# A language-model tower on one core: the exponential of the attention moved into the evacuation of the transposed logits, with a new timetable

## The chip, the cores and the metric

The kernel runs on one core of one Trainium2 chip. The metric is the device time of one execution in microseconds (us), lower is better. Engines are named as in the profile: PE is TensorE (matrix products and transposes; PEld is its loading of weights), DVE is VectorE, ACT is ScalarE, POOL is GpSimd, SP is SyncE, which here only starts transfers.

## The reference

128 sequences of 128 tokens, width 256, everything in fp32. An embedding with layer norm, one attention layer with 16 heads of width 16 and relative positions, and one gated feed-forward layer, each with a residual:

```python
h = layernorm(word[ids] + pos + type[types]) * gamma + beta
x = layernorm(h)
q, k, v = x @ Wq, x @ Wk, x @ Wv                     # 16 heads of 16
logits = (q k^T + q . Ek[rel] + k . Eq[rel] + Eq[rel] . Ek[rel]) * 16 ** -0.5
attn = softmax(logits)                                # over the keys
h = h + attn @ v + sum_m attn[l, m] * Ev[rel(l, m)]
x = layernorm(h); x_prev = x shifted by one token
h = h + sigmoid((mix of x, x_prev) @ Wr) * (relu((mix) @ Wk) ** 2 @ Wv)
```

`rel` is the clipped distance of two tokens, -64 to 64.

## The kernel before, in words

**Tiling.** The work is cut into 32 groups of four sequences (GB = 4). A group goes through some 50 kinds of steps; each kind occurs once, or up to 16 times (once per head, or once per eight token positions). One PSUM bank is 128x512 fp32, and nearly every step fills or empties one bank.

**The steps of one group, in the order of the data.** POOL gathers the words (`gather`, L453, four indirect transfers), DVE and POOL add, normalise and scale (`type` L686, `stats0`, `root0`, `apply0`, `gamma`, `beta`, `stats1`, `root1`, `apply1`). PE transposes (`turn1` L859), then multiplies for k and q (`k`, `q`); ACT and DVE split each product into three bf16 parts in turn (`k_first` on ACT, `k_left` on DVE, `k_second` on ACT, `k_third` on DVE, the same for q), and SP carries the parts through DRAM into `ks` and `qs`. PE computes the two relative terms, 16 steps each: `relq` (L886) into `rq`, `relk` (L901) into `rk`. ACT or DVE copies each of these 32 banks out; `RQ_ON_SCALAR` and `RK_ON_SCALAR` (L110, L111) say which are ACT's.

**The attention, head by head (u = 0 to 15).** `logits` on PE (L913): q k^T of four sequences and a transpose of `rk` added onto it, in one bank out of three (`LOGIT_BANK`). `logits` on DVE (L748): adds `rq`, writes the sum to `rq` and its row maximum to `mx`, four instructions. `centre` on POOL (L485): subtracts the maximum in place. `exp` on ACT (L565): the exponential of two heads in place, eight times a group. `probT` on PE (L927): four transposes into bank 4 or 5. `prob_out` on ACT (L570): the copy of that bank into `pt5`, which lies in the memory of `rk`. After every fourth head PE runs `weigh` (L935: probabilities times v and a column of ones for the row sums), ACT copies (`weigh_out`), PE transposes (`turn`), DVE copies (`turn_out`).

**After the attention.** `weigh_rel` on PE (L960) for the relative values; its result goes through DRAM into `orel` (SP, L401). `combine` on DVE (L772) adds `orel` and divides by the row sums, `residual` on POOL (L493) adds `h`, then `stats2` (L787, DVE, waits for `residual`), `root2` (POOL), `apply2` (DVE), `turn2` (PE), `turn2_out` and `scale_k` (ACT), `mix_r` and `mix_k` (DVE), `gate`, `key`, `value` (PE) with `gate_out`, `key_out`, `square` (ACT) and `value_out` (DVE), and `store` (SP).

**What sets the order.** `TIMETABLE` (L48) gives each kind of step a time of its first occurrence, a spacing and a count; a group starts LEN = 30 units after the one before. L299 sorts all steps of all groups by that time, and each engine issues its own steps in that order, each behind its semaphore waits. Within an engine nothing overtakes. Steps of three neighbouring groups are mixed: while group g is in its attention, group g+1 makes its k and q, group g-1 its feed-forward part, and group g+2 is gathered. The units are not microseconds; only the order counts. The banks a step uses are fixed by `bank_of` (L267), and a step on PE waits until the bank's last user was copied out.

Of the kernel before, what the change touches and what calls it, by code (L numbers as in the profile page):

```python
# [25 lines left out]
ACT = mybir.ActivationFunctionType  # L26
# [3 lines left out]
H, HD = 16, 16  # L30
R = 64
GB = 4
# [13 lines left out]
LOGIT_BANK = (1, 2, 3)  # L46
LEN = 30
TIMETABLE = dict(  # L48
    fetch=(-52.0, 0, 1),
    gather=(-50.7, 0.1, 4),  # L50
    position=(-45.9, 0, 1),
    type=(-44.6, 0, 1),
    stats0=(-34.6, 0, 1),
    root0=(-38.4, 0, 1),
    apply0=(-34.3, 0, 1),
    gamma=(-37.6, 0, 1),
    beta=(-28.5, 0, 1),
    stats1=(-28.9, 0, 1),
    root1=(-26.1, 0, 1),
    apply1=(-28.9, 0, 1),  # L60
    turn1=(-23.0, 1.9, 2),
    turn1_out=(-21.3, 0.6, 2),
    k=(-20.1, 0.2, 2),
    k_first=(-20.6, 2.0, 2),
    k_left=(-19.2, 0.7, 2),
    k_second=(-18.7, 0.2, 2),
    k_third=(-19.1, 2.6, 2),
    q=(-16.6, 2.6, 2),
    q_first=(-15.5, 1.9, 2),
    q_left=(-15.8, 2.0, 2),  # L70
    q_second=(-14.4, 1.8, 2),
    q_third=(-15.0, 2.4, 2),
    relq=(0.4, 0.2, 16),
    relk=(3.6, 0.1, 16),
    v=(4.3, 1.1, 2),
    v_out=(5.8, 1.4, 2),
    logits=(5.8, 1, 16),
    centre=(6.1, 1, 16),
    exp=(9.7, 2, 8),
    probT=(11.9, 1, 16),  # L80
    prob_out=(12.4, 1, 16),
    weigh=(16.0, 4, 4),
    weigh_out=(17.3, 4, 4),
    turn=(18.0, 4, 4),
    turn_out=(18.5, 4, 4),
    weigh_rel=(30.1, 0.7, 4),
    weigh_rel_out=(30.7, 0.4, 4),
    combine=(40.5, 0, 1),
    residual=(39.9, 0, 1),
    stats2=(41.7, 0, 1),  # L90
    root2=(44.2, 0, 1),
    apply2=(46.4, 0, 1),
    turn2=(48.5, 1.1, 2),
    turn2_out=(47.7, 1.7, 2),
    mix_r=(49.1, 0, 1),
    scale_k=(49.8, 0, 1),
    mix_k=(51.4, 0, 1),
    gate=(51.7, 0.2, 2),
    gate_out=(51.5, 1.2, 2),
    key=(52.7, 0.8, 2),  # L100
    key_out=(53.3, 1.3, 2),
    square=(53.7, 2.4, 2),
    value=(57.4, 0.8, 2),
    value_out=(60.4, 0.8, 2),
    store=(56.0, 0, 1))
PRODUCT_BANK = dict(turn1=(6, 0), k=(7, 6), q=(0, 7), v=(6, 7),
                    turn2=(6, 7), gate=(6, 7), key=(6, 7), value=(6, 7))
RK_BANK = (5, 1, 4, 0, 2, 3)
RQ_BANK = (0, 1, 3, 2)
RK_ON_SCALAR = (0, 2, 4, 5, 6, 7, 9, 10, 11, 15)  # L110
RQ_ON_SCALAR = (0, 1, 2, 3, 4, 7, 11, 12, 15)  # L111
SCALE = 1.0 / HD ** 0.5
LOWEST = -3.4028234e38
EPS_EMBED, EPS_NORM = 1e-12, 1e-5
# [2 lines left out]
def tower_kernel(nc, ids, types, word, pos, typ, gamma, beta, wq, wk, wv, eq, ek, ev,  # L117
                 wr_t, wk_t, wv_t, mu_r, mu_k, out):
    ctx = ExitStack()
    with ctx:  # L120
# [3 lines left out]
        def sem(name):  # L124
            return ctx.enter_context(nc.semaphore(name))
# [57 lines left out]
        ps = [ctx.enter_context(nc.psum_tensor(f"ps{i}", [P, 512], fp32)) for i in range(8)]  # L183
# [9 lines left out]
        rq3 = rq[:, :].rearrange("p (n m) -> p n m", m=S)  # L193
        pt5 = rk[:, :].rearrange("p (h x b y) -> p h x b y", x=S // 2, b=GB, y=2)
# [30 lines left out]
        empty = [sem(f"empty{i}") for i in range(8)]  # L225
# [17 lines left out]
        q_in = sem("q_in")  # L243
        k_in = sem("k_in")
        centred = sem("centred")
        exp_done = sem("exp_done")
        oav_out = sem("oav_out")
        orel_in = sem("orel_in")
        rden_ready = sem("rden_ready")
# [44 lines left out]
        def at(name, g, i):  # L294
# [5 lines left out]
                         key=lambda step: round(at(*step), 3))  # L300
        turn_no = {}
        used = [0] * 8
        for name, g, i in program:
            bank = bank_of(name, i)
# [198 lines left out]
        def _(act):  # L503
# [6 lines left out]
            def copy(dst, src):  # L510
                return nc.scalar.activation(dst, src, ACT.Copy)  # L511
# [50 lines left out]
                    copy(rk3[:, :, RC * c:RC * (c + 1)],  # L562
                         ps[bank][:, :].rearrange("p (l n) -> p n l", n=HB)).then_inc(empty[bank], 1)

            def exp(g, n):  # L565
                act.wait_ge(centred, H * g + 2 * n + 2)
                part = rq3[:, GB * 2 * n:GB * (2 * n + 2), :]
                nc.scalar.activation(part, part, ACT.Exp, scale=SCALE).then_inc(exp_done, 1)  # L568

            def prob_out(g, u):  # L570
                bank, n = place("probT", g, u)
                act.wait_ge(full[bank], n + 1)
                copy(pt5[:, u].rearrange("p x b y -> p b x y"),
                     ps[bank][:, :].rearrange("p (b x y) -> p b x y", b=GB, y=2)).then_inc(empty[bank], 1)

            def weigh_out(g, q):
                bank, n = place("weigh", g, q)
# [39 lines left out]
            def square(g, e):  # L617
# [4 lines left out]
                nc.scalar.activation(t, t, ACT.Square).then_inc(squared, 1)  # L622

            steps = dict(turn1_out=turn1_out, q_first=q_first, q_second=q_second, k_first=k_first, k_second=k_second,
                               v_out=v_out, relq=relq, relk=relk, exp=exp, prob_out=prob_out, weigh_out=weigh_out,
                               weigh_rel_out=weigh_rel_out, turn2_out=turn2_out, scale_k=scale_k, gate_out=gate_out, key_out=key_out, square=square)
            run(steps)

# [200 lines left out]
        def _(pe):  # L829
# [96 lines left out]

            def probT(g, u):  # L927
                bank, n = place("probT", g, u)
                pe.wait_ge(exp_done, H // 2 * g + u // 2 + 1)
                pe.wait_ge(empty[bank], n)  # L930
                for b in range(GB):
                    ins = transpose(ps[bank][:, b * S:(b + 1) * S], rq3[:, GB * u + b, :], start=True, stop=True)
                ins.then_inc(full[bank], 1)
# [59 lines left out]
            def value(g, i):  # L993
# [7 lines left out]
                              weigh=weigh, turn=turn, weigh_rel=weigh_rel, turn2=turn2, gate=gate, key=key,  # L1001
                              value=value)
# [38 lines left out]
```

## Time and profile before

| | |
|---|---|
| median of 3 runs (lowest to highest) | 2312.12 us (2310.61 to 2315.81) |
| profiled execution, its own time | 2311.46 us |
| its span in the trace | 2309.6 us |
| busy, share of the span: PE | 2129.9 us, 92% |
| PEld | 1736.6 us, 75% |
| DVE | 1648.2 us, 71% |
| ACT | 1432.4 us, 62% |
| POOL | 1130.7 us, 49% |
| mean granted clock of TensorE | 0.973 |

The busy time of PE comes from matmuls that overlap in the pipeline, so a row's length is more than the distance to the next row's start; distances from start to start are used for costs. A bracket at the end of a row of the timeline is the engine's idle time before it, with the instruction that ended it. A line number can be that of a helper: L511 is ACT's copy, L836 PE's transpose, L848 and L855 its products.

### The profile page before, as it was taken

To read this page: it belongs to the slowest core of one execution; us is meant where nothing else is said; L and a number is where in the kernel's file an instruction comes from. 1 tells how busy PE (TensorE), PEld (TensorE's weight loads), DVE (VectorE), ACT (ScalarE), POOL (GpSimd) and SP (SyncE) were. 2 spreads that over 40 slices of the span, in tenths; PEclk is the share of its full clock that TensorE was granted. 3 is DMA by queue.
4 is the path that set the end of the run, shared out by engine and by line. 5 is a ranking of instruction groups with operands and counts; after the bars stand their busy time and mean duration, and the time that the engine had idled before them with its cause. 6 is when DMAs were issued, how large, how long until landed. Compare 5 with 4: busy or idle time off the path is not lost.

```text
span 2309.6 us, 74184 instructions
## 1 busy us (share of the span) xinstructions
PE 2129.9 (92%) x29954; PEld 1736.6 (75%) x29954; DVE 1648.2 (71%) x6587; ACT 1432.4 (62%) x2403; POOL 1130.7 (49%) x969
## 2 busy tenths in 40 slices
PE   2899999999999999999999999999999999999995
PEld 0777877787877787877777777787877777877873
DVE  4676777776777786777776777776777776777762
ACT  3566676665666665666656676666666656676652
POOL 4454446554446554446544446554446554446330
PEclk9899999999999999999999999999999999999997
DMA  4543454543454543454543454543454543454511
GB/s 123 119 112 87 103 120 97 129 109 93 102 123 100 122 120 81 103 122 93 129 107 93 99 121 99 129 109 85 108 124 95 129 102 90 107 119 101 120 39 47
DMA packets 244991, 243.24 MB, mean 105 GB/s; under 512 B 156282, under 2 KB 224042, under 8 KB 232234
## 3 DMA queue, kind: packets, MB, share of 16 engines
q1 hardware_dynamic: 238506, 221.70, 41.4%
q0 software_dynamic: 6144, 16.79, 2.6%
q8 instruction: 239, 3.92, 0.7%
q14 instruction: 102, 0.84, 0.1%
HBM read 137.66 MB, written 100.68 MB: 103 GB/s over the span
## 4 chain that ended last, share of the span: by engine, by line
PE 62%; DVE 16%; POOL 14%; issue 6%; ACT 0%; DMA 0%; POOLq 0%; SPq 0%; DVEq 0%; ACTq 0%
PE ps L836 18%; PE ps L855 15%; PE ps L848 7%; PE ps L923 6%; POOL rows L460 6%; PE ps L909 5%; PE ps L947 5%; DVE rq L758 3%; POOL h L495 3%; POOL rq L490 3%; PE ps L969 2%; PE ps L897 2%; DVE bn L673 2%; DVE rq L738 2%; DVE rows L682 2%
## 5 line engine op out<-in xcount | busy, mean ns | idle before, releaser
L490 POOL TENSOR_TENSOR rq<-rq,mx 128x512 f32<-128x512 f32 x512 | 551.8, 1093 | 723.0 <-DVE mx L758 719.3
L923 PE MATMUL ps<-ks,qs 96*128 96x128 bf16 x2048 | 501.1, 282 | 56.1 <-DVE mx L758 56.1
L758 DVE CUSTOM_DVE_ANT_0 rq<-ps,rq 128x128 f32<-128x128 f32 x2048 | 463.2, 283 | 91.4 <-PE ps L836 91.0
L511 ACT ACTIVATE rk<-ps 128x512 f32<-128x512 f32 x832 | 482.1, 631 | 52.0 <-PE ps L909 31.3
L836 PE MATMUL ps<-ident,rk 128*128 128x128 f32 x2048 | 508.1, 298 | 0.0
L836 PEld LDWEIGHTS ps<-ident,rk 128*128 128x128 f32 x2048 | 300.4, 147 | 49.8 <-issue 19.6
L836 PE MATMUL ps<-ident,rq 128*128 128x128 f32 x2048 | 317.8, 282 | 1.0 <-ACT rk L511 0.8
L923 PEld LDWEIGHTS ps<-ks,qs 96*128 96x128 bf16 x2048 | 240.1, 117 | 93.2 <-DVE mx L758 63.4
L511 ACT ACTIVATE parts<-ps 128x512 bf16<-128x512 f32 x256 | 148.8, 594 | 243.8 <-DVE ps L715 139.0
L568 ACT ACTIVATE rq<-rq 128x1024 f32<-128x1024 f32 x256 | 270.1, 1055 | 47.0 <-POOL rq L490 47.0
L836 PEld LDWEIGHTS ps<-ident,rq 128*128 128x128 f32 x2048 | 254.1, 148 | 48.9 <-issue 40.5
L511 ACT ACTIVATE rq<-ps 128x512 f32<-128x512 f32 x288 | 165.1, 598 | 126.6 <-PE ps L897 120.5
L897 PE MATMUL ps<-ks,eqw 99*128 99x64 bf16 x4096 | 157.6, 194 | 35.7 <-DVE rq L738 21.0
L745 DVE COPY rk<-ps 128x512 f32<-128x512 f32 x192 | 123.9, 684 | 89.1 <-PE ps L909 89.1
L969 PE MATMUL ps<-rk,avt 128*16 128x64 f32 x8192 | 182.0, 244 | 4.6 <-issue 4.5
L897 PEld LDWEIGHTS ps<-ks,eqw 99*128 99x128 bf16 x4096 | 135.3, 98 | 62.1 <-DVE rq L738 30.3
L768 DVE COPY ot<-ps 128x272 f32<-128x272 f32 x128 | 56.1, 438 | 166.7 <-PE ps L836 166.7
L460 POOL DMA_INDIRECT rows<-in_word,idt x128 | 148.8, 1162 | 40.8 <-issue 40.1
L969 PEld LDWEIGHTS ps<-rk,avt 128*16 128x16 f32 x8192 | 153.8, 101 | 15.8 <-issue 11.0
L447 POOL TENSOR_SCALAR rstd<-mv 128x4 f32<-128x4 f32 x96 | 26.9, 280 | 283.2 <-DVE mv L677 283.2
L758 DVE DVE_READ_ACCUMULATOR2_ANT mx<- 128x1 f32 x2048 | 165.1, 81 | 0.4
L738 DVE COPY rq<-ps 128x512 f32<-128x512 f32 x224 | 142.6, 683 | 19.5 <-PE ps L897 18.7
(82 smaller groups left out, 3790.8 us busy)
## 6 DMA issues: line engine op xcount, KB each, us to landing
o_dram<-xrk SPq DMA_DIRECT2D x128, 256.0 KB, 4.8
k_dram<-parts SPq DMA_DIRECT2D x64, 384.0 KB, 2.8
ks<-k_dram SPq DMA_DIRECT2D x64, 384.0 KB, 5.5
q_dram<-parts SPq DMA_DIRECT2D x64, 384.0 KB, 6.7
qs<-q_dram SPq DMA_DIRECT2D x64, 384.0 KB, 5.2
ks<-k_dram SPq DMA_DIRECT2D x64, 256.0 KB, 7.0
qs<-q_dram SPq DMA_DIRECT2D x64, 256.0 KB, 6.3
orel<-o_dram SPq DMA_DIRECT2D x128, 128.0 KB, 2.6
```

The source lines that it names most:

```text
L460: gps.indirect_dma_start(rows[:, b * D:(b + 1) * D], None, word, bass.IndirectOffsetOnAxis(ap=idt[:, b:b + 1], axis=0)).then_inc(words_in, 16)
L490: gps.tensor_tensor(part, part, mx[:, GB * u:GB * (u + 1)].unsqueeze(2).broadcast_to([P, GB, S]), ALU.subtract).then_inc(centred, 1)
L511: return nc.scalar.activation(dst, src, ACT.Copy)
L568: nc.scalar.activation(part, part, ACT.Exp, scale=SCALE).then_inc(exp_done, 1)
L738: vec.tensor_copy(rq3[:, :, RC * c:RC * (c + 1)], ps[bank][:, :].rearrange("p (m n) -> p n m", n=HB)).then_inc(empty[bank], 1)
L758: ins = vec.tensor_tensor_reduce(out=rq3[:, n, :], in0=ps[bank][:, b * S:(b + 1) * S], in1=rq3[:, n, :], scale=1.0, scalar=LOWEST, op0=ALU ...
L836: return mm(dst, src, ident[:, :], is_transpose=True, **kw)
L848: ins = mm(dst[:, :], w[:, c * D + e * P:c * D + (e + 1) * P], src(c), start=c == 0, stop=c == CT - 1)
L855: ins = mm(dst[:, n * D:(n + 1) * D], src(c, 2 * i + n), w[:, c * D:(c + 1) * D], start=c == 0, stop=c == CT - 1)
L897: ins = mm(ps[bank][:, i * HB:(i + 1) * HB], eqw[0:KR1, S - 1 - m:TW - m], ks4[g % 2][0:KR1, :, m, :], start=True, stop=True)
L923: mm(dst, qs4[g % 2][0:KR, u, :, b], ks4[g % 2][0:KR, u, :, b], start=True, stop=False)
L969: ins = mm(ps[bank][32 * j:32 * j + HD, i * HB:(i + 1) * HB], avt[:, (S - 1 - l) * HD:(S - l) * HD], pt5[:, :, l // 2, :, l % 2], start=Tr ...
```

## The change

The step `exp` and its semaphore go. `probT` now transposes the centred logits and waits for `centre` itself, one head at a time; the step that empties its bank, now called `exp_out`, is the same ACT instruction with the exponential (and the scale) in place of the copy. `weigh`, `turn` and all other steps keep their code. `TIMETABLE` is set anew, so the order of the steps changes on every engine; which relq and relk banks ACT copies changes (from 19 to 20 of 32, relq 11 and relk 9), and so do the banks of relq and relk. What the new times change in the order of one group, as far as the prediction speaks of it:

| engine | before | after |
|---|---|---|
| PE | relk 0 to 7, v0, relk 8 to 15, v1, logits 0, 1, turn1 | v0, relk 0 to 15, v1, turn1, logits 0, 1, turn1 |
| PE | logits 0 to 4, k, logits 5, 6, then probT 0 | logits 0 to 2, k, logits 3, q (first half), logits 4, probT 0 |
| PE | probT 9, gate, probT 10, gate, turn, key, probT 11, key, probT 12 | probT 11, gate, gate, probT 12, weigh, key, probT 13, key |
| DVE | logits 0 to 4, combine, k_left0, logits 5, k_third0, k_left1, stats2, logits 6 | logits 0 to 2, combine, k_left0, k_third0, k_left1, logits 3 to 5, stats2, k_third1, logits 6 |
| DVE | q_third0, type, logits 10; stats0 behind turn_out1 | logits 12, type, stats0, logits 13 |
| DVE | relq copies 5, 6, 8, 9, 10, 13, 14 behind apply1 and value_out | relq copies 10, 12 to 15 behind apply1 and value_out |
| POOL | centre 0 to 3, gathers, residual, centre 4; root0 behind centre 15 | centre 0, 1, gathers, centre 2, residual, centre 3; root0 between centre 11 and 12 |
| ACT | prob_out 3, exp, q_first1, prob_out 4, weigh_out0, q_second1, prob_out 5, exp, turn2_out0 | q_second0, exp_out 3, weigh_out0, q_first1, exp_out 4, q_second1, turn2_out0, exp_out 5, 6, turn2_out1, exp_out 7 |

```diff
--- before.py
+++ after.py
@@ -46,69 +46,68 @@
 LOGIT_BANK = (1, 2, 3)
 LEN = 30
 TIMETABLE = dict(
-    fetch=(-52.0, 0, 1),
-    gather=(-50.7, 0.1, 4),
-    position=(-45.9, 0, 1),
-    type=(-44.6, 0, 1),
-    stats0=(-34.6, 0, 1),
-    root0=(-38.4, 0, 1),
-    apply0=(-34.3, 0, 1),
-    gamma=(-37.6, 0, 1),
-    beta=(-28.5, 0, 1),
-    stats1=(-28.9, 0, 1),
-    root1=(-26.1, 0, 1),
+    fetch=(-52.2, 0, 1),
+    gather=(-50.2, 0.1, 4),
+    position=(-43.6, 0, 1),
+    type=(-39.8, 0, 1),
+    stats0=(-39.8, 0, 1),
+    root0=(-40.5, 0, 1),
+    apply0=(-31.6, 0, 1),
+    gamma=(-30.0, 0, 1),
+    beta=(-26.2, 0, 1),
+    stats1=(-29.2, 0, 1),
+    root1=(-22.6, 0, 1),
     apply1=(-28.9, 0, 1),
-    turn1=(-23.0, 1.9, 2),
-    turn1_out=(-21.3, 0.6, 2),
-    k=(-20.1, 0.2, 2),
-    k_first=(-20.6, 2.0, 2),
-    k_left=(-19.2, 0.7, 2),
-    k_second=(-18.7, 0.2, 2),
-    k_third=(-19.1, 2.6, 2),
-    q=(-16.6, 2.6, 2),
-    q_first=(-15.5, 1.9, 2),
-    q_left=(-15.8, 2.0, 2),
-    q_second=(-14.4, 1.8, 2),
-    q_third=(-15.0, 2.4, 2),
-    relq=(0.4, 0.2, 16),
+    turn1=(-23.6, 3.0, 2),
+    turn1_out=(-23.0, 1.0, 2),
+    k=(-19.3, 0.1, 2),
+    k_first=(-17.8, 0.2, 2),
+    k_left=(-19.3, 0.1, 2),
+    k_second=(-17.8, 1.4, 2),
+    k_third=(-19.3, 3.1, 2),
+    q=(-19.0, 3.4, 2),
+    q_first=(-16.2, 2.4, 2),
+    q_left=(-15.8, 2.3, 2),
+    q_second=(-15.0, 2.0, 2),
+    q_third=(-15.5, 2.9, 2),
+    relq=(0.3, 0.15, 16),
     relk=(3.6, 0.1, 16),
-    v=(4.3, 1.1, 2),
-    v_out=(5.8, 1.4, 2),
-    logits=(5.8, 1, 16),
-    centre=(6.1, 1, 16),
-    exp=(9.7, 2, 8),
-    probT=(11.9, 1, 16),
-    prob_out=(12.4, 1, 16),
-    weigh=(16.0, 4, 4),
-    weigh_out=(17.3, 4, 4),
-    turn=(18.0, 4, 4),
-    turn_out=(18.5, 4, 4),
-    weigh_rel=(30.1, 0.7, 4),
-    weigh_rel_out=(30.7, 0.4, 4),
-    combine=(40.5, 0, 1),
-    residual=(39.9, 0, 1),
-    stats2=(41.7, 0, 1),
-    root2=(44.2, 0, 1),
-    apply2=(46.4, 0, 1),
-    turn2=(48.5, 1.1, 2),
-    turn2_out=(47.7, 1.7, 2),
-    mix_r=(49.1, 0, 1),
-    scale_k=(49.8, 0, 1),
-    mix_k=(51.4, 0, 1),
-    gate=(51.7, 0.2, 2),
-    gate_out=(51.5, 1.2, 2),
-    key=(52.7, 0.8, 2),
-    key_out=(53.3, 1.3, 2),
-    square=(53.7, 2.4, 2),
-    value=(57.4, 0.8, 2),
-    value_out=(60.4, 0.8, 2),
-    store=(56.0, 0, 1))
+    v=(3.0, 2.9, 2),
+    v_out=(6.2, 1.4, 2),
+    logits=(7.8, 1, 16),
+    centre=(8.2, 1, 16),
+    probT=(12.3, 1, 16),
+    exp_out=(12.6, 1, 16),
+    weigh=(16.4, 4, 4),
+    weigh_out=(15.7, 4, 4),
+    turn=(17.5, 4, 4),
+    turn_out=(18.6, 4, 4),
+    weigh_rel=(30.2, 0.6, 4),
+    weigh_rel_out=(30.1, 1.0, 4),
+    combine=(40.3, 0, 1),
+    residual=(40.4, 0, 1),
+    stats2=(42.9, 0, 1),
+    root2=(43.8, 0, 1),
+    apply2=(44.7, 0, 1),
+    turn2=(47.3, 1.3, 2),
+    turn2_out=(47.2, 1.7, 2),
+    mix_r=(49.2, 0, 1),
+    scale_k=(50.9, 0, 1),
+    mix_k=(51.0, 0, 1),
+    gate=(53.7, 0.4, 2),
+    gate_out=(52.3, 1.3, 2),
+    key=(55.2, 0.1, 2),
+    key_out=(53.7, 2.2, 2),
+    square=(54.8, 1.3, 2),
+    value=(58.2, 0.9, 2),
+    value_out=(59.8, 1.5, 2),
+    store=(52.5, 0, 1))
 PRODUCT_BANK = dict(turn1=(6, 0), k=(7, 6), q=(0, 7), v=(6, 7),
                     turn2=(6, 7), gate=(6, 7), key=(6, 7), value=(6, 7))
-RK_BANK = (5, 1, 4, 0, 2, 3)
-RQ_BANK = (0, 1, 3, 2)
-RK_ON_SCALAR = (0, 2, 4, 5, 6, 7, 9, 10, 11, 15)
-RQ_ON_SCALAR = (0, 1, 2, 3, 4, 7, 11, 12, 15)
+RK_BANK = (1, 2, 3, 4, 0, 5)
+RQ_BANK = (3, 2, 1, 0)
+RK_ON_SCALAR = (0, 1, 4, 5, 7, 9, 10, 14, 15)
+RQ_ON_SCALAR = (0, 1, 2, 3, 4, 5, 6, 7, 8, 9, 11)
 SCALE = 1.0 / HD ** 0.5
 LOWEST = -3.4028234e38
 EPS_EMBED, EPS_NORM = 1e-12, 1e-5
@@ -243,7 +242,6 @@
         q_in = sem("q_in")
         k_in = sem("k_in")
         centred = sem("centred")
-        exp_done = sem("exp_done")
         oav_out = sem("oav_out")
         orel_in = sem("orel_in")
         rden_ready = sem("rden_ready")
@@ -562,16 +560,12 @@
                     copy(rk3[:, :, RC * c:RC * (c + 1)],
                          ps[bank][:, :].rearrange("p (l n) -> p n l", n=HB)).then_inc(empty[bank], 1)
 
-            def exp(g, n):
-                act.wait_ge(centred, H * g + 2 * n + 2)
-                part = rq3[:, GB * 2 * n:GB * (2 * n + 2), :]
-                nc.scalar.activation(part, part, ACT.Exp, scale=SCALE).then_inc(exp_done, 1)
-
-            def prob_out(g, u):
+            def exp_out(g, u):
                 bank, n = place("probT", g, u)
                 act.wait_ge(full[bank], n + 1)
-                copy(pt5[:, u].rearrange("p x b y -> p b x y"),
-                     ps[bank][:, :].rearrange("p (b x y) -> p b x y", b=GB, y=2)).then_inc(empty[bank], 1)
+                nc.scalar.activation(pt5[:, u].rearrange("p x b y -> p b x y"),
+                                     ps[bank][:, :].rearrange("p (b x y) -> p b x y", b=GB, y=2),
+                                     ACT.Exp, scale=SCALE).then_inc(empty[bank], 1)
 
             def weigh_out(g, q):
                 bank, n = place("weigh", g, q)
@@ -622,7 +616,7 @@
                 nc.scalar.activation(t, t, ACT.Square).then_inc(squared, 1)
 
             steps = dict(turn1_out=turn1_out, q_first=q_first, q_second=q_second, k_first=k_first, k_second=k_second,
-                               v_out=v_out, relq=relq, relk=relk, exp=exp, prob_out=prob_out, weigh_out=weigh_out,
+                               v_out=v_out, relq=relq, relk=relk, exp_out=exp_out, weigh_out=weigh_out,
                                weigh_rel_out=weigh_rel_out, turn2_out=turn2_out, scale_k=scale_k, gate_out=gate_out, key_out=key_out, square=square)
             run(steps)
 
@@ -926,7 +920,7 @@
 
             def probT(g, u):
                 bank, n = place("probT", g, u)
-                pe.wait_ge(exp_done, H // 2 * g + u // 2 + 1)
+                pe.wait_ge(centred, H * g + u + 1)
                 pe.wait_ge(empty[bank], n)
                 for b in range(GB):
                     ins = transpose(ps[bank][:, b * S:(b + 1) * S], rq3[:, GB * u + b, :], start=True, stop=True)
```

## Rows read from the trace of the kernel before

**Rows 1.** Timeline of DVE at line 778, `combine` (start us, length us, ...)

```profile
215.00 1.89 DVE L778 TENSOR_TENSOR h<-ot,orel 128x1024 f32<-128x1024 f32 x1
...
2155.32 1.88 DVE L778 TENSOR_TENSOR h<-ot,orel 128x1024 f32<-128x1024 f32 x1
```

**Rows 2.** Who waited for whom, 157.7 to 2123.3 us: total, times, longest

```profile
PE ps L923 <- DVE mx L758: 49.6, 28, 3.1
...
PE ps L897 <- DVE rq L738: 15.8, 28, 0.9
...
ACT parts L511 <- DVE ps L715: 125.2, 104, 2.3
```

**Rows 3.** Timeline of PE within one group

```profile
1054.67 0.60 PE L836 MATMUL ps<-ident,rq 128*128 128x128 f32 x4
1056.91 0.29 PE L923 MATMUL ps<-ks,qs 96*128 96x128 bf16 x1 [1.64 <-DVE mx L758]
...
1061.44 1.12 PE L947 MATMUL ps<-rk,vx 128*17 128x128 f32 x32
1062.49 0.29 PE L923 MATMUL ps<-ks,qs 96*128 96x128 bf16 x1
...
1063.42 0.60 PE L836 MATMUL ps<-ident,rq 128*128 128x128 f32 x4
1063.86 0.28 PE L923 MATMUL ps<-ks,qs 96*128 96x128 bf16 x1
...
1067.08 0.66 PE L836 MATMUL ps<-ident,mrows 128*128 128x128 f32 x4 [1.27 <-DVE mrows L682]
```

**Rows 4.** Windows: stretch, length, busy PE, PEld, DVE, ACT, POOL, PEclk, DMA share, GB/s

```profile
1124.00:1131.90 7.90, 6.24 (x37) 4.24 (x39) 7.81 (x45) 4.30 (x7) 7.02 (x7) 0.78 0.50 124
```

**Rows 5.** Windows, DVE's stretch from logits 0 to logits 15

```profile
1040.80:1074.20 33.40, 30.49 (x263) 24.40 (x261) 30.62 (x158) 20.89 (x34) 26.22 (x23) 1.00 0.50 123
```

**Rows 6.** Groups by line and form, DVE, 1040.8 to 1074.2 us (busy, mean ns, idle before)

```profile
L758 DVE CUSTOM_DVE_ANT_0 rq<-ps,rq 128x128 f32<-128x128 f32 x64 | 14.4, 284 | 2.6 <-PE ps L836 2.6
...
L694 DVE SCALAR_TENSOR_TENSOR rows<-dtype_,tyf,rows 128x256 f32<-128x256 f32 x4 | 2.3, 646 | 0.1
...
L673 DVE BATCH_NORM_STATS2 bn<-h 128x6 f32<-128x256 f32 x4 | 1.4, 413 | 1.8 <-POOL h L495 1.8
...
L677 DVE BATCH_NORM_AGGREGATE mv<-bn 128x2 f32<-128x6 f32 x4 | 0.4, 160 | 0.0
```

**Rows 7.** Timeline of DVE, start of `combine` and what follows it

```profile
1046.09 0.55 DVE L776 RECIPROCAL rden<-ot 128x64 f32<-128x64 f32 x1
...
1049.61 0.69 DVE L715 TENSOR_TENSOR ps<-ps,parts 128x512 f32<-128x512 f32 x1
```

**Rows 8.** Timeline of POOL, first gathers of two groups, and a residual

```profile
906.59 2.32 POOL L460 DMA_INDIRECT rows<-in_word,idt  x1 [1.10 <-issue]
...
1046.17 1.11 POOL L460 DMA_INDIRECT rows<-in_word,idt  x1 [0.16 <-issue]
...
1051.79 2.36 POOL L495 TENSOR_TENSOR h<-h,hid 128x1024 f32<-128x1024 f32 x1
```

**Rows 9.** Timeline of DVE, `stats2` of the group gathered late

```profile
915.12 1.41 DVE L673 BATCH_NORM_STATS2 bn<-h 128x6 f32<-128x256 f32 x4 [3.28 <-POOL h L495]
```

**Rows 10.** Groups by line and form, whole span

```profile
L490 POOL TENSOR_TENSOR rq<-rq,mx 128x512 f32<-128x512 f32 x512 | 551.8, 1093 | 723.0 <-DVE mx L758 719.3
...
L511 ACT ACTIVATE rk<-ps 128x512 f32<-128x512 f32 x832 | 482.1, 631 | 52.0 <-PE ps L909 31.3 <-PE ps L836 19.9
...
L568 ACT ACTIVATE rq<-rq 128x1024 f32<-128x1024 f32 x256 | 270.1, 1055 | 47.0 <-POOL rq L490 47.0
...
L609 ACT ACTIVATE mrows<-ps 128x512 f32<-128x512 f32 x64 | 38.2, 597 | 21.1 <-PE ps L855 18.1
```

**Rows 11.** Groups by line, DVE, 40 to 56 us (prologue)

```profile
L694 DVE SCALAR_TENSOR_TENSOR rows<-dtype_,tyf,rows 128x256 f32<-128x256 f32 x4 | 1.7, 478 | 0.0
```

**Rows 12.** Timeline of PE, relq of the first group

```profile
66.91 3.43 PE L897 MATMUL ps<-ks,eqw 99*128 99x64 bf16 x56 [4.58 <-DVE rq L738]
```

## The prediction, made before the changed kernel was run

> **What bounds the kernel now.** I read the page's shares first, then the steady period, then the waits by length, then TensorE's order of instructions in one period, and last what DVE, POOL and ACT do where TensorE waits. TensorE has by far the largest share there, which alone does not say that it is the bound in each stage. The addition in `combine` returns after 28 groups 1940.3 us later [rows 1], so a group takes 69.3 us. The reader is to see that TensorE's waits inside a period are few, and that they end with DVE, never with ACT: 49.6 us in 28 groups at the logits and 15.8 us at relq [rows 2]. One period shows them in place [rows 3]. The four transposes that start at 1054.67 need 0.44 us to the next start (as from 1063.42 to 1063.86), yet the next logits step starts 2.24 us later: 1.80 us lost (1.64 shown as idle). Before turn2 1.27 us is shown idle, about 1.4 from start to start; at relq it is 15.8/28 = 0.56, counted as 0.6. Together 3.8 us of a period. In the groups without the wait before turn2 the same 1.4 goes another way: after the wait at the logits the granted clock of 7.9 us is 0.78 [rows 4], between its two levels, 1.2 and 2.4 GHz, and 0.22 x 7.9 = 1.7 us. So TensorE's own work fills about 65.5 of 69.3 us.
>
> The cause of the 1.80 lies two engines away. DVE stands 1.8 us in `stats2` until POOL has added the residual [rows 6], and the reductions of the logits, which empty TensorE's PSUM banks, are queued behind it. POOL adds the residual at 1051.79, straight behind four gathers that began at 1046.17 [rows 8], so they hold it for 5.62 us. How tight this is shows at 906.59: a gather that took 2.32 us delays DVE's `stats2`, whose wait is then 3.28 instead of 1.8 [rows 8, 9]; that group's wait on TensorE is 3.1, the longest [rows 2].
>
> **The exponential.** Removed: 256 activations of 1055 ns [rows 10], 8.4 us of ACT a group, and the hop through ACT between centring and transposing. Added: the exponential in the copies out of PSUM. The trace has no exponential from PSUM; the copy into the same tile takes 631 ns, and another function from PSUM, the tanh, 597 [rows 10]. Half an old exponential is 528 ns. So the new one lies between 0 and 0.1 us from the copy on either side; I take 631, the row with the same output pattern. 512 of them at 0.1 would be 51 us of ACT, but 1.6 us a group against 8.4 removed cannot make ACT the bound. As TensorE waits for no ACT instruction in a period, the removal itself buys nothing on the path; it buys room for another order.
>
> **The evacuations.** ACT takes 20 instead of 19 of the 32 per group, one more of 0.6. At relq ACT now takes ten of the first eleven, so that TensorE no longer waits there for DVE, which stands in `apply1` and `value_out`: the 0.6 goes. The relk steps lose the v product that stood in their middle. ACT's nine copies and DVE's seven run side by side, with six banks of lead. Bounds: 0, and the 0.6 that relq, which has four banks, loses now; I take 0.2, nearer to 0 for the two banks more. That the first logits step needs all of them emptied costs nothing, because v1 and a turn1 stand between; without that cover the last copies, some 1.3 us, would be waited for.
>
> **The order around the logits.** Time T runs from TensorE's first logits step, by PE's start-to-start times: 0.93 a logits step, 0.44 four transposes, 1.05 a weigh [rows 3]. The vector engine's list must be walked, since everything else hangs on it. `combine` (3.5, [rows 7]) moves ahead of logits 3: logits 0 to 2 are reduced by T+4.5, combined by 8.0. Then k_left0 and k_third0 stand side by side and DVE waits between them for ACT's second part, a copy of 0.6 and two hand-overs, about 0.8; k_left1 ends at 10.6, logits 3 to 5 at 13.1. On POOL the gathers move ahead of centre2: centre1 ends at 4.4, gathers 10.2, centre2 11.2, residual 13.6. So stats2 waits 0.5 instead of 1.8, and TensorE has meanwhile the emptied banks of logits 3 to 5: the 1.80 goes. With apply2 done at 20.7, before TensorE asks for it at about 21.2, the 1.4 before turn2 goes as well. **Late next**, four places, with DVE's stretch walked on:
> - q_left0 ends at 17.5, and ACT's q_second0 waits for it with exp_out3 queued behind; exp_out3 ends 18.6 to 18.7, and weigh0, due at 17.9, starts 0.9 late. That such waits of ACT are real shows in its 125.2 us behind left-overs [rows 2], which cost nothing so far.
> - q_left1 is behind logits 8 and ends at 23.0; behind ACT's q_second1 stand turn2_out0 (two activations) and exp_out5, ending 25.2; probT7, due 24.8, is 0.5 late.
> - turn2_out1 stands ahead of exp_out7: weigh1 0.3 late.
> - `type` and `stats0` now both lie ahead of logits 13, and POOL's root0, which waits for stats0, ahead of centre12. DVE's busy time from logits 0 to 15 was 30.6 [rows 5]; less three of the 16 reductions (14.4/16 each, 2.7) and plus stats0 (1.4 and 0.4, all [rows 6]) it is 29.7. With 1.4 until the first reduction and 3.1 of waits (0.8 twice, 0.5 at the residual, 1.0 where it comes upon TensorE and ACT) stats0 ends at 34.2. root0 and the centring of 1.1 us [rows 10] put the end of centre12 at 36.8. TensorE comes to probT12 at 36.4: 0.5 late.
> These are 2.2 us, with relk 2.4 to 2.5. Each is bounded by 0 (the queue came earlier) and by about twice itself, since four to six hand-overs of 0.1 to 0.2 us lie in each; I take the middle.
>
> POOL's gathers also wait for the token numbers, fetched by SP behind the `orel` loads; they are worked to land near T+1.4, three microseconds before they are needed, so I count nothing, and put the loss of that cover among the rivals. SP's store and partial outputs keep their order. Prologue: TensorE's wait of 4.58 us for a relq copy on DVE [rows 12] comes only after 14 steps instead of nine, so about 2 us less. The tail behind the last group's weigh_rel has the same instructions in the same order: 0.
>
> What hides `type` is in question. It takes 646 ns an instruction in the stretch [rows 6] and 478 in the prologue [rows 11], where POOL was idle. In the changed order POOL mostly stands waiting then, which would make `type` 4 x 0.17 = 0.7 us shorter; I keep 646, as centre11 ends only just before.
> The Trainium skill, "SBUF — State Buffer", section "SBUF: two separate sides", says that a VectorE instruction with two SBUF inputs and a reading GpSimd instruction exclude each other for a whole instruction. By that rule `type` would be at its short time, the last wait would go and the sum would be 0.5 x 31 = 17 us lower, about 2247; the rows show a longer instruction, though by a part of a POOL instruction of 1.1 us and not a whole one.
>
> **Sum.** The profiled execution took 2311.46 us, span 2309.6, 0.7 below the median of the runs. Gone: 3.8 x 31 = 118, two long waits of 1.4 each = 3, prologue 2. Added: 2.45 x 31 = 76. 2311.5 - 123 + 76 = 2264 us.
>
> **Rivals.**
> 1. TensorE becomes the whole bound: the new waits are covered, as ACT has lost a third of its work in that stretch. For it: the gate products now stand ahead of probT12 and give DVE time. Against it: DVE's stretch is nearly as long as TensorE's. 2311.5 - 123 = 2188; with a quarter of the waits left, 2207. Chance 0.25.
> 2. Slower by the gathers: where SP's fetch lands late, or a gather is as long as the one at 906.59 more often, POOL's residual, DVE's stats2 and all later reductions shift by as much, as that group shows. DVE's list has no slack of its own any more behind stats2. It decides once gathers start 1.4 us later than T+4.4 (new waits 2.45 + 1.4 = 3.8); 3 us late gives 1.6 x 31 = 50 more, 2361. For it: gathers start two microseconds earlier in the group than now. Against: the fetch is a transfer of 2 KB with 3 us in hand. Chance 0.14.
> 3. The change does nothing to the time: the exponential was beside the path, and the waits only change places, 3.8 for 3.8: 2312, chance 0.06.
>
> **How the numbers follow.** The forecast has 0.55, spread over new waits of 1.1 to 3.6 us a group, 2222 to 2300. Faster by over 0.2% (4.6 us, about what a measurement of this kernel can tell from no change) are forecast and rival 1: 0.80; within 0.2%, 0.06; slower 0.14. The range 2200 to 2318 leaves out the lowest part of rival 1 (0.07) and most of rival 2 (0.12).
>
> **What would show it.** Right: a group of about 67.9 us; no idle time of TensorE behind DVE's reductions in the middle of the logits; none at relq; DVE's wait for the residual under 1 us; small waits of TensorE behind ACT's copies of probabilities and behind POOL's centring; exponentials from PSUM near 0.63 us; a granted clock at the higher level throughout the logits. Wrong: TensorE idle 2 us or more at one place, above all with DVE behind POOL's residual; or waits at relk or before turn2 that add up to those removed.

## The result, and the profile after

| | before | after |
|---|---|---|
| median | 2311.85 us (4 runs beside the changed kernel) | 2279.93 us (4 runs, 2277.57 to 2282.53) |
| ratio, 95% interval | | 0.9865 (0.9847 to 0.9883) |
| span in the trace | 2309.6 us | 2275.7 us |
| busy: PE, DVE, ACT, POOL | 92%, 71%, 62%, 49% | 93%, 71%, 53%, 50% |
| mean granted clock of TensorE | 0.973 | 0.985 |

The change is worth 31.9 us; 47 were forecast. The page of the changed kernel, its busy shares and two groups (line, busy us, mean ns, idle before):

```profile
PE 2113.1 (93%) x29954; PEld 1729.8 (76%) x29954; DVE 1612.0 (71%) x6555; ACT 1198.7 (53%) x2179; POOL 1131.4 (50%) x969
...
L917 PE MATMUL ps<-ks,qs 96*128 96x128 bf16 x2048 | 499.8, 281 | 2.6 <-DVE mx L752 2.6
L566 ACT ACTIVATE rk<-ps 128x512 f32<-128x512 f32 x512 | 319.2, 646 | 61.7 <-PE ps L830 61.0
```

The exponential out of PSUM takes 646 ns, 15 more than the copy it replaces [rows 10]; ACT is busy 234 us less in all. TensorE stands idle behind DVE's reductions at the logits once, for 2.6 us, in the whole run; it was 49.6 us in 28 groups [rows 2].

The waits of the changed kernel, 160 to 2120 us (total, times, longest):

```profile
PE ps L941 <- DVE ot L762: 31.4, 29, 1.2
PE ps L941 <- DVE parts L714: 29.4, 28, 2.2
PE ps L830 <- DVE parts L714: 4.8, 22, 0.2
...
DVE bn L667 <- POOL h L493: 20.3, 28, 1.8
```

These answer to [rows 2]. The waits at the logits and at relq behind DVE are no longer in the list. DVE's wait for the residual was 1.8 in the group of [rows 6] and 0.7 on the mean here. In their place `weigh` (L941) waits twice a group. A plain group shows where, TensorE's timeline:

```profile
973.35 1.12 PE L941 MATMUL ps<-rk,vx 128*17 128x128 f32 x32 [0.74 <-DVE parts L714]
...
978.40 0.63 PE L830 MATMUL ps<-ident,mrows 128*128 128x128 f32 x4 [0.23 <-DVE parts L714]
...
992.76 1.11 PE L941 MATMUL ps<-rk,vx 128*17 128x128 f32 x32 [1.18 <-DVE ot L762]
```

0.74 at weigh0, 0.23 before the second half of turn2, 1.18 at weigh2. By the measure of the prediction, from start to start (the transposes before them start at 972.01, 977.57 and 990.93 and need 0.44), they cost 0.90, 0.39 and 1.39. `weigh` and `turn` use bank 0 for every u, and so does the first half of q. weigh0 therefore waits until DVE's q_third0 has emptied that bank, weigh2 until DVE's second `turn_out` has; that one stands behind `type`, `stats0`, logits 13, mix_k and logits 14.

The period, DVE's timeline at `combine` (L772), 28 groups apart, answers to [rows 1]:

```profile
208.44 1.86 DVE L772 TENSOR_TENSOR h<-ot,orel 128x1024 f32<-128x1024 f32 x1
...
2120.99 2.56 DVE L772 TENSOR_TENSOR h<-ot,orel 128x1024 f32<-128x1024 f32 x1
```

(2120.99 - 208.44)/28 = 68.3 us, against 69.3. Groups in which TensorE has no idle time but these three waits take 67.4 to 67.8, on the mean 67.6 (one from 959.47 to 1026.95); before, groups without idle time but the waits of [rows 2] and [rows 3] took 68.8 to 69.2, on the mean 68.9. Many groups are up to 1.3 longer by short idle times at relq, relk or `weigh_rel` that the profile puts down to "issue", as before. Six of 32 take 69.0 to 70.0, about 1.9 more than the plain ones. POOL's timeline shows one of the six and the next group:

```profile
1027.48 2.31 POOL L458 DMA_INDIRECT rows<-in_word,idt  x1 [0.96 <-DMA tyt<-in_types]
...
1095.91 1.11 POOL L458 DMA_INDIRECT rows<-in_word,idt  x1 [0.16 <-issue]
```

The first gather waits 0.96 us for the token numbers that SP fetched, and then takes 2.31 instead of 1.11. DVE and TensorE of that group:

```profile
1036.97 1.40 DVE L667 BATCH_NORM_STATS2 bn<-h 128x6 f32<-128x256 f32 x4 [1.82 <-POOL h L493]
```

```profile
1042.23 1.91 PE L941 MATMUL ps<-rk,vx 128*17 128x128 f32 x32 [2.15 <-DVE parts L714]
```

weigh0 waits 2.15 instead of 0.74 and itself takes 1.91 instead of 1.12. The window around it (length, busy of PE, PEld, DVE, ACT, POOL, granted clock, DMA share, GB/s) says why:

```profile
1042.00:1044.00 2.00, 1.77 (x32) 1.34 (x32) 2.00 (x12) 0.00 (x0) 0.27 (x1) 0.50 1.10 266
```

After TensorE has stood idle for 2.15 us the granted clock is 0.50, the lower of its two levels, 1.2 GHz; around weigh0 of the plain group above, with its 0.74 idle, it is 1.00 (971 to 975 us).

### The profile page after: what moved, and what is told of

Its sections match the earlier page's. It is cut to its first block, busy times and chain, and to the rows that moved or that the text cites. A ratio compares the mean times of both kernels' runs of the same rounds, so it can differ in the third digit from the quotient of the medians.

```text
span 2275.7 us, 73928 instructions
## 1 busy us (share of the span) xinstructions
PE 2113.1 (93%) x29954; PEld 1729.8 (76%) x29954; DVE 1612.0 (71%) x6555; ACT 1198.7 (53%) x2179; POOL 1131.4 (50%) x969
## 4 chain that ended last, share of the span: by engine, by line
PE 47%; DVE 25%; POOL 14%; issue 9%; ACT 1%; DMA 1%; SPq 1%; DVEq 0%; POOLq 0%; ACTq 0%
PE ps L849 11%; DVE rq L752 9%; PE ps L830 8%; PE ps L963 7%; POOL rows L458 6%; PE ps L842 6%; PE ps L891 5%; PE ps L903 5%; DVE xrk L794 4%; POOL rq L488 4%; PE ps L941 3%; POOL h L493 3%; DVE rows L688 2%; DVE bn L667 2%; PE ps L917 2%
## 5 line engine op out<-in xcount | busy, mean ns | idle before, releaser
L566 ACT ACTIVATE rk<-ps 128x512 f32<-128x512 f32 x512 | 319.2, 646 | 61.7 <-PE ps L830 61.0
L830 PEld LDWEIGHTS ps<-ident,rk 128*128 128x128 f32 x2048 | 294.6, 144 | 52.3 <-issue 29.4
L830 PE MATMUL ps<-ident,rq 128*128 128x128 f32 x2048 | 304.7, 274 | 1.4 <-POOL rq L488 1.2
L830 PEld LDWEIGHTS ps<-ident,rq 128*128 128x128 f32 x2048 | 247.7, 145 | 27.5 <-issue 16.5
L509 ACT ACTIVATE pv<-ps 128x512 f32<-128x512 f32 x128 | 76.5, 598 | 249.7 <-PE ps L941 249.7
L941 PE MATMUL ps<-rk,vx 128*17 128x128 f32 x4096 | 145.6, 282 | 63.1 <-DVE ot L762 31.4
L509 ACT ACTIVATE rk<-ps 128x512 f32<-128x512 f32 x288 | 146.5, 612 | 91.7 <-PE ps L903 91.3
L509 ACT ACTIVATE rq<-ps 128x512 f32<-128x512 f32 x352 | 183.4, 619 | 14.6 <-PE ps L891 10.6
L941 PEld LDWEIGHTS ps<-rk,vx 128*17 128x17 f32 x4096 | 108.7, 97 | 92.8 <-issue 91.2
L891 PE MATMUL ps<-ks,eqw 99*128 99x64 bf16 x4096 | 147.3, 193 | 18.9 <-DMA ks<-k_dram 12.1
```

Of the source, the lines that this page charges most:

```text
L566: nc.scalar.activation(pt5[:, u].rearrange("p x b y -> p b x y"), ps[bank][:, :].rearrange("p (b x y) -> p b x y", b=GB, y=2), ACT.Exp, sc ...
L830: return mm(dst, src, ident[:, :], is_transpose=True, **kw)
L891: ins = mm(ps[bank][:, i * HB:(i + 1) * HB], eqw[0:KR1, S - 1 - m:TW - m], ks4[g % 2][0:KR1, :, m, :], start=True, stop=True)
L941: ins = mm(ps[bank][32 * j:32 * j + VW, b * S:(b + 1) * S], vx4[:, b, hd, :], pt5[:, hd, :, b, :], start=True, stop=True, tile_position=(0 ...
```

## The experiments

Each ratio is to runs of the kernel before on the same chip. The first theory was the prediction's: the exponential alone is beside the path, the order around the logits and the sharing of evacuations bring the time, and they need the exponential gone from its old place. Rival: the exponential itself is what counts.

**1. The exponential alone**: in the changed kernel, the timetable, banks and shares of before.

```diff
-TIMETABLE (new), RK_BANK, RQ_BANK, RK_ON_SCALAR, RQ_ON_SCALAR (new)
+TIMETABLE of before without exp, prob_out named exp_out; banks and shares of before
```

> The exponential moved into the copy out of PSUM, but the timetable, the banks and the shares of ACT and DVE as before. My theory: TensorE's three waits in a group end with DVE, none with ACT, so the move alone buys nothing: 2312 within 8 us either way, a group of 69.3 us, the waits of DVE for POOL's residual (1.8 us) and of TensorE behind it (1.66 us) unchanged, ACT's share down from 62% to about 52%. Rival, the step through ACT was on the path: 2295 or less.

Measured: 2307.8 us (10 runs), ratio 0.9992 (0.9982 to 1.0001). Its waits, 160 to 2120 us:

```profile
DVE bn L667 <- POOL h L493: 54.6, 28, 3.3
PE ps L917 <- DVE mx L752: 49.2, 28, 3.1
...
PE ps L891 <- DVE rq L732: 16.6, 27, 1.0
```

All three waits of before are back at their old sizes, with ACT at 52%. A tenth of the span taken off an engine that nobody waits for is worth nothing that can be measured.

**2. The order alone**: the kernel before with the new timetable, banks and shares.

```diff
+    exp=(11.5, 2, 8),
```

> The new timetable, banks and shares, with the exponential as its own step on pairs of heads again, put as early as the order allows (ahead of the copy of every second head). My theory: the new order needs the shorter way from centring to transposing. Head 2 would wait for the centring of head 3, which stands behind POOL's residual, and for 1.1 us of ACT: some 3 us more in a group there and 1 more at head 12, so 2340 to 2410 us. Rival, the order alone makes the gain and the fusion only relieves ACT: 2280 within 10.

Measured: 2455.41 us (4 runs), ratio 1.0621 (1.0605 to 1.0637). The direction is the one expected, the size larger. Its waits, 160 to 2120 us:

```profile
PE ps L836 <- ACT rq L568: 145.6, 107, 3.9
```

TensorE's probT (L836 is the transpose) stands 145.6 us behind ACT's separate exponentials. By TensorE's timeline that is 2.7 us a group at head 2 and 0.8 at head 12, where 3 and 1 were expected, and besides 1.3 at head 6 and 0.6 at head 10, which were not. With the exponential as a step of its own, where this run has it, the new order loses: the two edits are not two gains to be added. Other places of that step were not tried.

**3. The shares alone undone**: RK_ON_SCALAR and RQ_ON_SCALAR of before in the changed kernel.

```diff
-RK_ON_SCALAR = (0, 1, 4, 5, 7, 9, 10, 14, 15)
-RQ_ON_SCALAR = (0, 1, 2, 3, 4, 5, 6, 7, 8, 9, 11)
+RK_ON_SCALAR = (0, 2, 4, 5, 6, 7, 9, 10, 11, 15)
+RQ_ON_SCALAR = (0, 1, 2, 3, 4, 7, 11, 12, 15)
```

> The changed kernel with the earlier lists of relq and relk banks that ACT copies (19 instead of 20, and DVE takes relq 5, 6 and 8 again), banks and timetable new. My theory: the wait of TensorE for DVE at relq comes back, as DVE reaches its relq copies only behind two other steps: 0.6 to 1.3 us in a group, 2298 to 2320 us. Rival, the shares do not matter beside the order of the logits: 2280 within 6.

Measured: 2309.77 us (10 runs), ratio 1.0001 (0.9991 to 1.001). So the new order gains nothing without the new shares, and these are worth 30 us in it. The new shares in the old order were not run; what they would give there stays open (the wait at relq there is 15.8 us in 28 groups [rows 2]). The waits of this run, 160 to 2120 us:

```profile
PE ps L891 <- DVE rq L732: 16.8, 78, 0.3
PEld ps L903 <- ACT rk L509: 10.2, 56, 0.2
```

16.8 us of it return as TensorE's waits at relq, 10.2 as waits of its weight loads at relk. What the order saves at the logits is then spent there, at `weigh` and behind the late gathers.

**4. The fetch earlier** on SP's queue, ahead of the `orel` loads it stood behind.

```diff
-    fetch=(-52.2, 0, 1),
+    fetch=(-57.2, 0, 1),
```

> The changed kernel with SP's fetch of the token numbers put ahead of the last partial output and the loads of orel. In six of 32 groups of the changed kernel the first gather starts about 1 us late and takes 2.1 to 2.6 instead of 1.1 us, and those groups last about 69.5 instead of 67.5 us. Theory: the fetch lands late behind the loads of orel; then all gathers start 4.6 us after the first logits step, no group is long for that reason, and 6 x 1.9 = 11 us go: 2268 within 4. Rival, the late gathers have another cause (code or descriptors of the gather): still some four to eight late groups, 2280 within 4.

Measured: 2268.0 us (5 runs), ratio 0.9816 (0.9803 to 0.9829). Two late gathers are left of six, POOL's timeline:

```profile
886.13 2.26 POOL L458 DMA_INDIRECT rows<-in_word,idt  x1 [1.01 <-issue]
...
1842.02 2.27 POOL L458 DMA_INDIRECT rows<-in_word,idt  x1 [1.00 <-issue]
```

These wait for "issue", not for the fetch. They belong to the same two groups whose gathers are long in the kernel before, at 906.59 [rows 8] and here,

```profile
1878.54 2.35 POOL L460 DMA_INDIRECT rows<-in_word,idt  x1 [1.08 <-issue]
```

and to two of the six of the changed kernel:

```profile
890.68 2.26 POOL L458 DMA_INDIRECT rows<-in_word,idt  x1 [1.01 <-issue]
...
1848.57 2.29 POOL L458 DMA_INDIRECT rows<-in_word,idt  x1 [1.00 <-issue]
```

So the fetch is the cause in four groups of the six; the time expected was met, though it counted on all six. What makes the other two long stays open.

**5. The second `turn_out` earlier** on top of 4, straight behind `stats0` instead of three steps later, to free bank 0 for weigh2.

```diff
+EARLY = {('turn_out', 1): 20.5}
-            return g * LEN + first + apart_ * i
+            return g * LEN + EARLY.get((name, i), first + apart_ * i)
```

> The changed kernel with the early fetch, and turn_out1 on DVE straight behind stats0, three steps earlier. In the changed kernel weigh2 waits 1.18 us in every group for bank 0, which turn_out1 empties. My theory: this wait goes and nothing takes its place, 1.0 to 1.2 us in a group, 2231 to 2240 us. Rival, the stretch of DVE is the bound and the wait moves to the centring of head 12 or to mix_k ahead of key: 2255 to 2268.

Measured: 2236.37 us, ratio 0.9682 (0.9669 to 0.9695). The wait named `ot` is gone, and the time lies in the range expected. Behind DVE are left, 160 to 2120 us:

```profile
PE ps L942 <- DVE parts L715: 24.7, 29, 2.2
PE ps L831 <- DVE parts L715: 6.3, 28, 0.2
```

**6. The first left-over of q earlier** on top of 4, to free bank 0 for weigh0.

```diff
-    q_left=(-15.8, 2.3, 2),
+    q_left=(-16.5, 3.0, 2),
```

> The changed kernel with the early fetch, and q_left0 on DVE ahead of k_third1 and logits 6, so that ACT's second part is ready when DVE comes to q_third0. In the changed kernel weigh0 waits 0.75 us in every group for bank 0, which the first half of q holds until q_third0. My theory: DVE loses its stop of 0.7 us between the two steps, q_third0 ends so much earlier, and weigh0 no longer waits; the later wait of weigh2 stays, as it depends on DVE's whole stretch: 0.5 to 0.8 us in a group, 2243 to 2254 us against 2268 with the early fetch alone. Rival, weigh0 then waits for ACT's copy of head 3, which ends almost as late: 2262 to 2270.

Measured: 2270.32 us, ratio 0.9823 (0.981 to 0.9836): no gain on 4, a miss. The time is about the rival's, but the wait is another than the one it named. Besides weigh2's there is now, 160 to 2120 us:

```profile
PE ps L830 <- DVE parts L714: 28.4, 29, 1.0
```

weigh0 no longer waits, but turn2's second half waits 1.0 for bank 7, which DVE's second q_third empties.

**7. Both moves** (5 and 6 together).

> Early fetch, q_left0 and turn_out1 early together. If both waits go for good, 0.75 and 1.18 us and the 0.2 before turn2 add up: 2203 to 2215 us, a group of about 65.3. If DVE's stretch is the bound behind them, only part: 2225 to 2245.

Measured: 2238.41 us, ratio 0.969 (0.9677 to 0.9703), the rival's case: the same as 5 alone. Where 0.7 us a group went shows in DVE's timeline of 5 and of 7, each from TensorE's step k of the group (1007.42 and 1009.67):

```profile
1022.73 1.39 DVE L677 TENSOR_SCALAR mrows<-h,mv,rstd 128x256 f32<-128x256 f32 x4
...
1027.16 0.68 DVE L715 TENSOR_TENSOR parts<-ps,parts 128x512 bf16<-128x512 f32 x1
```

```profile
1024.28 2.11 DVE L677 TENSOR_SCALAR mrows<-h,mv,rstd 128x256 f32<-128x256 f32 x4
...
1029.44 0.68 DVE L715 TENSOR_TENSOR parts<-ps,parts 128x512 bf16<-128x512 f32 x1
```

and in POOL's timeline of 7:

```profile
1024.24 1.03 POOL L489 TENSOR_TENSOR rq<-rq,mx 128x512 f32<-128x512 f32 x1
```

apply2 begins 0.70 earlier than in 5 (1024.28 - 1009.67 = 14.61, against 15.31), which puts it beside POOL's centring, and takes 2.11 instead of 1.39. So the second q_third ends 20.45 us behind k, against 20.42: the gain is eaten on the spot.

**8. All of 7, and the first left-overs of k as early as they can stand.**

```diff
-    k_left=(-19.3, 0.1, 2),
-    k_first=(-17.8, 0.2, 2),
+    k_left=(-19.5, 0.1, 2),
+    k_first=(-18.1, 0.1, 2),
```

> As the one with both, and k_left1 ahead of k_third0 (and k_first1 ahead of k_second0 on ACT), which takes the other stop of 0.7 us out of DVE's stretch. If DVE's stretch is still the bound, up to 0.7 us a group less than the one with both, 15 to 22 us; if TensorE alone is, the same as that one within 4 us.

Measured: 2237.87 us, ratio 0.9684 (0.9671 to 0.9697). Nothing changes, the wait for bank 7 (28.6 us in 30 groups) included. The time is that of the case "TensorE alone is the bound"; experiment 11 shows that the bound was not TensorE, but that bank.

**9. apply2 out of POOL's way**, on top of 7: the second left-over of q, with ACT's part for it, ahead of apply2.

```diff
-EARLY = {('turn_out', 1): 20.5}
+EARLY = {('turn_out', 1): 20.5, ('q_first', 1): -14.35, ('q_left', 1): -15.35, ('q_second', 1): -14.25}
```

> As the run with both moves (2238 us), but the second left-over of q, with ACT's first part of it, now stands ahead of apply2 on DVE, so that apply2 starts 0.6 us later, when POOL has finished its centring and waits. Theory (apply2 was lengthened from 1.40 to 2.11 us by POOL's centring beside it, and this ate the gain of the two moves): apply2 falls back to about 1.4 to 1.5 us, q_third1 ends about 0.7 earlier, TensorE's wait of 1.0 before turn2's second half falls to 0.3: 2216, between 2212 and 2225. Rival (DVE's list as a whole is the bound there, or apply2 stays long for another reason): within 5 us of 2238.

Measured: 2273.24 us, ratio 0.9849 (0.9833 to 0.9866), a miss of both theories. ACT, then DVE:

```profile
1042.19 0.60 ACT L510 ACTIVATE parts<-ps 128x512 bf16<-128x512 f32 x1 [2.08 <-DMA k_dram<-parts]
```

```profile
1042.82 0.70 DVE L710 TENSOR_TENSOR ps<-ps,parts 128x512 f32<-128x512 f32 x1 [2.18 <-ACT parts L510]
1043.43 1.37 DVE L677 TENSOR_SCALAR mrows<-h,mv,rstd 128x256 f32<-128x256 f32 x4
```

apply2, now with POOL idle, is back at 1.37, as the theory had it. But the buffer `parts` has one place for each half, shared by k and q: ACT's part of the second half of q must wait until SP's transfer has read the second half of k. I had not walked that queue. TensorE now waits for apply2 (1.47 before turn2 in this group), and the wait for bank 7, 28.8 us in 7, is still there:

```profile
PE ps L831 <- DVE mrows L677: 42.1, 29, 1.8
PE ps L831 <- DVE parts L715: 21.6, 28, 0.8
```

**10. As 9, and the second q_third ahead of logits 9.**

```diff
+... ('q_third', 1): -13.7
```

> As the run before, and also q_third1 ahead of logits 9 instead of behind it, 0.85 us earlier still. Theory (that one bank is what TensorE waits for): its wait before turn2's second half, 28.8 us in all, goes, 2208, between 2204 and 2216. Rival (DVE is the bound in this stretch): a later wait on DVE's reductions or on weigh takes its place, 2225 to 2240.

Measured: 2264.61 us, ratio 0.9809 (0.9792 to 0.9825). The wait for bank 7 is gone, the one for apply2 (41.8 us in 29 groups) remains, so the time lies above both ranges. Experiment 11, which has the second q_third at the same place, leaves ACT's order as it was and has no such wait, is 2264.61 - 2225.5 = 39 us faster. That this is the price of the wait for `parts` is argued, not shown: the place of the left-over differs as well.

**11. The second half of q earlier on DVE alone**, on top of 7: left-over between logits 7 and 8, q_third ahead of logits 9, ACT's order untouched.

```diff
-EARLY = {('turn_out', 1): 20.5}
+EARLY = {('turn_out', 1): 20.5, ('q_left', 1): -14.25, ('q_third', 1): -13.3}
```

> As the run with both moves (2238 us), but on DVE the second left-over of q stands between logits 7 and 8 and q_third1 ahead of logits 9 instead of behind it; ACT keeps its order, so its first part of that half still waits for no transfer. Theory (the 0.7 us by which apply2 was lengthened is what keeps TensorE's bank at turn2's second half full): q_third1 ends 0.7 earlier, the wait of 1.0 there falls to 0.3 or less: 2217, between 2205 and 2226. Rival (DVE's list as a whole is the bound): the wait comes back at a later place, within 6 us of 2238.

Measured: 2225.5 us (2224.15 to 2227.17), ratio 0.9634 (0.9617 to 0.965), at the upper end of the theory's range. The waits of TensorE, 160 to 2120 us, the first three, and apply2 in the groups by form:

```profile
PE ps L831 <- POOL rq L489: 12.4, 29, 0.4
PE ps L904 <- issue: 4.0, 7, 1.1
PE ps L942 <- DVE parts L715: 3.4, 3, 1.4
```

```profile
L677 DVE TENSOR_SCALAR mrows<-h,mv,rstd 128x256 f32<-128x256 f32 x128 | 65.9, 574 | 3.2 <-POOL rstd L448 3.2
```

The wait for bank 7 is gone. Of the 21 us of the theory 13 came: TensorE now waits 12.4 us for POOL's centring, by its timeline always at probT12, so a later wait did come back in part, as the rival had it. apply2 is still lengthened, and DVE is busy 1634.7 us, 6 more than in 7, yet the run is 13 us faster: DVE's list as a whole was not the bound in 7, one bank was. A group takes

```profile
212.29 1.85 DVE L773 TENSOR_TENSOR h<-ot,orel 128x1024 f32<-128x1024 f32 x1
...
2069.79 2.56 DVE L773 TENSOR_TENSOR h<-ot,orel 128x1024 f32<-128x1024 f32 x1
```

(2069.79 - 212.29)/28 = 66.3 us, and the prediction's estimate of TensorE's own work was 65.5. This version beats both kernels: 2.4% under the changed one.

## Why the prediction was right, and where it was off

The direction and the likeliest case came out: new waits in place of long ones, and a plain group shorter by 68.9 - 67.6 = 1.3 us, where 3.8 - 2.45 = 1.35 was forecast. That the two agree so closely is luck: behind it stand terms that were right, terms that were wrong and cancelled, and two that were missing.

- **The exponential at nothing**: right, by experiment 1. Its 646 ns lie inside the bound of 631 and 0.1 on either side.
- **Logits 1.80, turn2 1.4, relq 0.6, all gone**: right but for a rest at turn2. The list of waits has no logits and no relq; at turn2 the wait for apply2 is gone, and 0.23 is left in the second half, for another bank. The gathers ahead of centre 2 did what the walk of POOL's queue said.
- **weigh0, 0.9 late by exp_out3 behind q_second0**: the size was right (0.90 from start to start), the cause only half. The profile names DVE's q_third0, which must empty bank 0. In the plain group it ends at 973.20, and exp_out3 at 973.01; weigh0 starts at 973.35. Experiment 6 brought both forward and the wait went, so it does not tell them apart.
- **probT7 0.5, weigh1 0.3, probT12 0.5, relk 0.2**: not there. That is 1.5 of the 2.45 us, and none of it shows as idle time of TensorE. probT12 is a near miss: its weight loads do wait for the centring, hidden behind the gate products. `type` takes 479 ns, against 646 in [rows 6]; at 646 the centring would have come about 4 x 0.167 = 0.7 later, by an estimate from these two rows. In the plain group shown `type` starts at 984.77 and ends at 986.44, and POOL is idle all that time. The weight loads' wait, `type`, and POOL's idle time:

```profile
PEld ps L830 <- POOL rq L488: 8.5, 23, 0.5
```

```profile
L688 DVE SCALAR_TENSOR_TENSOR rows<-dtype_,tyf,rows 128x256 f32<-128x256 f32 x128 | 53.5, 479 | 1.1
```

```profile
988.40 0.23 POOL L445 TENSOR_SCALAR rstd<-mv 128x4 f32<-128x4 f32 x1 [5.14 <-DVE mv L671]
```

- **weigh2, 1.18 (1.39 from start to start)**: missing, the largest new wait. The prediction walked DVE's list to `stats0` and POOL behind it, and did not ask what else lies behind `type` and `stats0` on DVE: the second `turn_out`, and so bank 0. It is of the size of what did not come, so the sum per group held by cancelling: 0.90, 0.39 and 1.39 are 2.7, against 2.45. Experiment 5 shows it as a wait that can be moved away: 2268.0 - 2236.4 = 31.6 us.
- **The fetch, counted at nothing with 3 us in hand**: mis-sized, and the largest single reason found for the 16 us by which the time lies above the forecast. In four groups of 32 the gather came late by it; such a group takes about 1.9 more, 4 x 1.9 = 7.6. Moving the fetch gives back 2279.93 - 2268.0 = 11.9 us by the medians, 4.9 between the two profiled executions. That is rival 2 in four groups, where its price, 1.6 over every group, was for all of them.
- **Two long waits of 1.4 each, 3 us, gone**: they did not go. The two gathers that are long in the kernel before are long in the changed one too, and such a group still takes about 1.9 more; TensorE's wait only moved from the logits (3.1) to weigh0 (2.15). There the prediction's own sign of being wrong, TensorE idle 2 us or more at one place with DVE behind the residual, came up in six groups. These 3 us and the 7.6 are two thirds of the 16; the rest was not followed.
- **The shares, 0.6 a group less 0.2**: experiment 3 gives 30 us, some 0.96 a group. relk, entered as a loss of 0.2, shows no wait for a copy with the new shares; with the old ones in this order the weight loads wait 10.2/28 = 0.36 there.
- **Rival 1, TensorE as the whole bound, 2188**: not in the changed kernel, but what it supposed, that the new waits can be covered, came out in experiment 11. Four moves of DVE's steps and one of SP's bring a group to 66.3 us, 0.8 above the 65.5 that it was worked out from.

The Trainium skill, "SBUF — State Buffer", section "SBUF: two separate sides", by which `type` would be at its short time, agrees with 479 ns beside an idle POOL. As it said, TensorE had no wait at probT12. The price put on that, 17 us, is a slip, as 0.5 x 31 is 15.5; the time did not come out at 2247, because weigh2 and the late gathers were not in the sum.

## What to carry to other kernels

Work taken off an engine that nobody waits for is worth nothing by itself (0.9992); here it paid by the order that it allowed, together with new shares (1.0001 without them), and the order did not pay with the step left as it was (1.0621). When a step is moved ahead in an in-order queue, walk every step that is now behind it up to the one that frees a bank or a buffer: weigh2 and `parts` were both missed by stopping one step early. After a move that brings nothing, look for the instruction that became longer and for the wait one bank further on before calling the engine the bound: experiment 11 found 13 us behind experiment 7.

## What the runs showed of the hardware

apply2, an instruction of DVE with one fp32 tensor as input, is lengthened by a POOL instruction beside it. The groups of apply2 by form, first in the changed kernel, then in experiment 7:

```profile
L676 DVE TENSOR_SCALAR mrows<-h,mv,rstd 128x256 f32<-128x256 f32 x128 | 45.2, 412 | 3.2 <-POOL rstd L447 3.2
```

```profile
L677 DVE TENSOR_SCALAR mrows<-h,mv,rstd 128x256 f32<-128x256 f32 x128 | 66.1, 576 | 3.2 <-POOL rstd L448 3.2
```

Four of them lose 4 x 0.164 = 0.66 us beside one centring, which itself stays at 1.03 us. By the same section of the Trainium skill, where an instruction like this runs in a mode that uses both ports, the later of the two would be held until the earlier has ended. In the group shown that is 1025.27, 0.99 us behind apply2's start; it took 0.72 longer. So the runs agree that it is held up, and show less than the whole of it; which mode it runs in no run shows.

The first gather of a group takes 1.11 us or, in a few groups, 2.1 to 2.6, both behind a late fetch and without one. No run here tells why.
